# Second attention: the last of each batch's eight sums over heads moves from VectorE to GpSimd

## What was changed

For the unit i = 3, u = 1 of each batch, GpSimd makes the sum over 16 heads as four additions of halves (8, 4, 2 and 1 values for each of 64 queries), the first three into a new buffer `halves`, the last into `den`. They stand in GpSimd's program right before that unit's product. VectorE waits for the last of them in place of its reduction, and then takes the reciprocal as before. The other seven sums of a batch stay as they are.

```diff
+    LAST = U - 1, 1
...
+        halves = sb("halves", [P, HQ, 8])
...
+        summed, halved = sem("summed"), sem("halved")
...
+            def sums(b, i, u):
+
+                n = b * N + 2 * i + u
+                pool.wait_ge(e_ready, n + 1)
+                pool.wait_ge(rden_ready, n - DENS + 1)
+                e = ex[:, i % 2, HQ * u:HQ * (u + 1), :]
+                for m in (8, 4, 2, 1):
+                    last = den[:, (2 * i + u) % DENS, :].unsqueeze(2) if m == 1 else halves[:, :, 0:m]
+                    pool.tensor_tensor(last, e[:, :, 0:m], e[:, :, m:2 * m], ALU.add).then_inc(summed if m == 1 else halved, 1)
+                    if m > 1:
+                        pool.wait_ge(halved, 3 * b + (8, 4, 2).index(m) + 1)
+                    e = halves
+
...
                 for i in range(U):
                     for u in range(2):
+                        if (i, u) == LAST:
+                            sums(b, i, u)
                         probabilities(b, i, u)
...
                 den_n, rden_n = den[:, (2 * i + u) % DENS, :], rden[:, (2 * i + u) % DENS, :]
-                dve.tensor_reduce(den_n, ex[:, i % 2, HQ * u:HQ * (u + 1), :], AX.X, ALU.add)\
-                    .then_inc(den_ready, 1)
+                if (i, u) == LAST:
+                    dve.wait_ge(summed, b + 1)
+                    dve.sem_inc(den_ready, 1)
+                else:
+                    dve.tensor_reduce(den_n, ex[:, i % 2, HQ * u:HQ * (u + 1), :], AX.X, ALU.add)\
+                        .then_inc(den_ready, 1)
```

## What the kernel has to compute

```python
def _L1_xattn_ref(query, key, value, Wq, bq, Wk, bk, Wv, bv, Wo, bo):
    ...
    scores = jnp.einsum('bhqd,bhkd->bhqk', q, k) / jnp.sqrt(jnp.float32(D_K))
    probs = jax.nn.softmax(scores, axis=1)
    attn = jnp.einsum('bhqk,bhkd->bhqd', probs, v)
    ...
x = x + _L1_xattn_ref(_layernorm(x, axis=-1), ctx_1024, ctx_1024, ...)
```

## Where the time went without the edit

| | before |
|---|---|
| median of 3 runs | 1606.78 us (1605.56 to 1607.78) |
| profiled execution, own time | 1608.93 us |
| its span | 1607.1 us |
| TensorE matmul busy | 1381.1 us (86%) |
| VectorE busy | 1166.4 us (73%) |
| GpSimd busy | 1084.7 us (67%) |
| ScalarE busy | 941.7 us (59%) |
| maxima over heads, VectorE, L1237, 128 times | 153.0 us, mean 1195 ns |
| sums over heads, VectorE, L1251, 128 times | 154.6 us, mean 1208 ns |
| products, GpSimd, L1199, 128 times | 253.2 us, mean 1982 ns |

### Its profile

The page is one execution under the profiler, slowest core; times in us unless marked ns, Lnnn a source line. Parts: engine busy times, 40 slices in busy tenths (PEclk is TensorE's granted clock), DMA queues, the critical chain, the costliest instruction groups (busy, mean ns, idle before and its releaser), DMA issues. The chain is left out here.

```text
span 1607.1 us, 38278 instructions
## 1 busy us (share of the span) xinstructions
PE 1381.1 (86%) x12965; PEld 1155.6 (72%) x12994; DVE 1166.4 (73%) x2820; ACT 941.7 (59%) x2055; POOL 1084.7 (67%) x826
## 2 busy tenths in 40 slices
PE   2799999999858866989889898735999999999996
PEld 2577777777646644666666665435999999999996
DVE  4488888888948854999999999673555556655563
ACT  0588887887823335666666665372555555555553
POOL 3888888988225523767677777524777777777774
PEclk7799999999989987999999999767999999999998
DMA  5777777788210016545355464097777777778774
GB/s 198 161 190 213 187 189 209 174 204 222 87 33 0 0 46 131 126 107 124 102 113 118 98 135 84 15 384 263 210 216 212 206 214 217 212 207 229 211 203 113
DMA packets 115620, 255.71 MB, mean 159 GB/s; under 512 B 14880, under 2 KB 74528, under 8 KB 109280
## 3 DMA queue, kind: packets, MB, share of 16 engines
q1 hardware_dynamic: 74832, 151.32, 36.4%
q0 software_dynamic: 37440, 102.26, 23.1%
q10 hardware_dynamic: 3280, 1.25, 0.3%
HBM read 193.70 MB, written 61.08 MB: 159 GB/s over the span
## 5 line engine op out<-in xcount | busy, mean ns | idle before, releaser
L1199 POOL TENSOR_TENSOR c_pr<-c_ex,c_rden 128x1024 f32<-128x1024 f32 x128 | 253.2, 1982 | 130.4 <-DVE c_rden L1256 129.7
L2014 PE MATMUL e_ps_y<-e_w_high,e_hT 128*128 128x256 f32 x1248 | 231.5, 285 | 10.4 <-DMA e_w_low<-weights_low,low_at 10.0
L1998 PE MATMUL e_ps_h<-e_rowsT,e_w_high 128*128 128x256 f32 x1248 | 238.5, 284 | 1.7 <-DMA e_w_low<-weights_low,low_at 1.7
L1831 ACT ACTIVATE e_h<-e_ps_h,e_b_now 128x256 f32<-128x256 f32 x312 | 129.6, 466 | 168.6 <-PE e_ps_h L1998 153.8
L333 ACT ACTIVATE a_pr<-a_masked,a_nmx 128x256 f32<-128x256 f32 x512 | 216.9, 499 | 2.7 <-DVE a_nmx L484 2.7
L1889 POOL DMA_INDIRECT e_w_low<-weights_low,low_at x156 | 162.2, 1040 | 61.3 <-issue 36.0
L1998 PEld LDWEIGHTS e_ps_h<-e_rowsT,e_w_high 128*128 128x128 f32 x1248 | 200.9, 192 | 2.1 <-issue 2.1
L2014 PEld LDWEIGHTS e_ps_y<-e_w_high,e_hT 128*128 128x128 f32 x1248 | 191.0, 189 | 14.3 <-issue 13.9
L484 DVE CUSTOM_DVE_ANT_0 a_masked<-a_ps_s,a_mask_f 128x256 f32<-128x256 f32 x512 | 186.3, 420 | 6.8 <-PE a_ps_s L648 3.8
L1935 DVE TENSOR_TENSOR e_hT<-e_h,e_hT 128x512 fp32r<-128x512 f32 x156 | 108.1, 693 | 109.1 <-ACT e_hT L1839 108.1
L1237 DVE TENSOR_REDUCE c_mxb<-c_ps_s 128x64 bf16<-128x1024 f32 x128 | 153.0, 1195 | 46.6 <-PE c_ps_s L1361 43.8
(11 more groups left out here) (229 smaller groups left out, 3083.8 us busy)
## 6 DMA issues: line engine op xcount, KB each, us to landing
a_w_whole<-in_w SPq DMA_DIRECT2D x16, 1024.0 KB, 8.4
weights_low<-a_w_low SPq DMA_DIRECT2D x16, 1024.0 KB, 5.5
w<-in_w SPq DMA_DIRECT2D x8, 2048.0 KB, 22.5
a_k_stacked<-k_parts SPq DMA_DIRECT2D x96, 128.0 KB, 7.0
c_k_stacked<-k_parts SPq DMA_DIRECT2D x96, 128.0 KB, 4.4
k_parts<-a_k_parts SPq DMA_DIRECT2D x16, 384.0 KB, 8.3
q_parts<-a_q_parts SPq DMA_DIRECT2D x16, 384.0 KB, 8.9
a_q_stacked<-q_parts SPq DMA_DIRECT2D x16, 384.0 KB, 4.7
```

The costliest lines, as they stand in the source:

```text
L1199: pool.tensor_tensor(pr[:, i, :, qs].rearrange("p h q -> p q h"), ex[:, i % 2, qs, :], rden[:, (2 * i + u) % DENS, :].unsqueeze(2).to_broa ...
L1831: last = act.activation(h[:, p % 2, i, :], ps_h[:, f, :], ACT.Relu, bias=b1[:, f:f + 1])
L1998: last = pe.matmul(ps_h[:, f, :], w1_pair((w_high, w_low)[a], p)[:, c, P * (f % 2):P * (f % 2 + 1)], rowsT[b][:, c, :], start=c == 0 and ( ...
L2014: last = pe.matmul(ps_y[:, t, :], hT[a][:, p % 2, i, P * t:P * (t + 1)], w2_pair((w_high, w_low)[b], p)[:, i, :], start=p == 0 and t == 0 ...
```

## A guess before measuring

The prediction took VectorE to bound the kernel where the change acts. It summed 15 x 2.3 = 34.5 us and about 3.5 us for the last batch to +38 us, less a few us of waits: 1642 us, range 1629 to 1654.

## Timing with the edit

Slower: a run takes 2.5% more time than it did.

| | before | after |
|---|---|---|
| median | 1606.17 us (4 runs, 1605.45 to 1607.78) | 1647.87 us (4 runs, 1646.80 to 1648.19) |
| ratio | | 1.0252, 95% interval 1.0239 to 1.0265 |
| profiled execution, own time | 1608.93 us | 1648.08 us |
| its span | 1607.1 us | 1646.3 us |
| VectorE busy | 1166.4 us | 1147.6 us |

The change made the kernel slower by 41.7 us in the medians, 39.2 us between the two profiled spans. VectorE lost 18.8 us of work and GpSimd got 40.8 us more.

A forecast was written before the change was run, and what follows sets the result against it.

The forecast's parts named there:

- The reciprocal starts about 2.3 us later in every batch.: At each batch's edge, reciprocal near 831.5 instead of 829.19, behind 2.8 us of additions and 0.2 us of handing over.
- Maxima, shifts, scores and exponentials move with it; no second stall.: Behind the reciprocal, this work and GpSimd's product and bias additions move by the same amount, with little slack.
- a few us of short waits for scores that may vanish: VectorE's short waits for scores might vanish, taking a few us off the total of +38 us.
- About 3.5 us for the last batch.: In the last batch, where no maxima lie between, the change adds about 3.5 us.
- VectorE sets the pace; time given to or taken from VectorE should come through almost whole.: Where the change acts, VectorE bounds: two reductions fill 38.7 and 37.1 of 99 us, waits only 0.9 and 4.3.
- strongest way to the other side: At each batch's edge, GpSimd's sum is ready in time, saving 1.21 us 16 times: about 1588 us; faster given 2%.

## Looking back

### Why the prediction was right in its time, and where it was wrong

The main cause: in each batch VectorE waited for GpSimd's four additions instead of making a 1.21 us reduction, and everything behind it in VectorE's program came later. The wait was 3.39 us in the batch read (3.33 to 3.45 in the batches 1 to 13, counted from 0), the reciprocal came 2.22 us later, and 2.08 us of that stayed in an ordinary batch (27.72 against 25.64 us). With the additions left on GpSimd but VectorE making the sum itself, the kernel took 1608.66 us against 1608.13 of the kernel before. With the additions moved ahead of one product of GpSimd it took 1606.71 against 1608.13, and with only the last of the four left 1606.91. So it was not GpSimd's load, but how late in its program the result came against the moment when VectorE needed it.

- **"The reciprocal starts about 2.3 us later in every batch."** Right: 2.22 us. The four additions, put at 2.8 us and 0.2 us for handing over, ran in the trace after from 844.19 to 847.12, and the reciprocal began at 847.26. Their means were 1266, 731, 399 and 299 ns; the line through two other operations of GpSimd had given 1264, 727, 460 and 320. The Trainium skill, "GPSIMD Engine Reference", section 3.1, gives about 2.6 cycles of 1.2 GHz an element for an addition of two tensors. An estimate from it is 2.17 ns, and this trace agrees within 4%: (1266 - 731) / 256 = 2.09 ns between the two longest additions.
- **"Maxima, shifts, scores and exponentials move with it; no second stall."** Right for the order of the work: 2.08 of the 2.22 us stayed. The prediction's "a few us of short waits for scores that may vanish" was 0.17 us a batch: the sixth maxima of a batch waited 0.35 us before and 0.17 after. The short wait of the second maxima, 0.39 to 0.55 us, stayed as it was.
- **"About 3.5 us for the last batch."** Partly. The last reciprocal of all waited 5.36 us, since GpSimd ran behind there, and the last batch grew by 4.83 us. But 2.3 us of what had been lost up to that reciprocal was given back right behind it. There VectorE had waited 2.23 us for TensorE in the trace before, and now waited for nothing.
- **Not foreseen: three batches that lost 1.4 us more.** In the trace after, TensorE's granted clock fell to its lower level of 1.2 GHz for some us in three batches (7, 12 and 14), maxima there waited 1.54, 1.56 and 1.16 us for scores, and these batches grew by 3.5 us each instead of 2.1. In the trace before, the clock was full from 640 to 987 us; it fell again behind that, but no maxima between 640 and 1020 us waited over 0.59 us. That is some 4 us of the 39, about the difference to the 35 us forecast. That the rest fits so well is in part luck: the last batch lost 1.3 us more than forecast and later phases 1.3 us, while 2.3 us were given back.
- **"VectorE sets the pace; time given to or taken from VectorE should come through almost whole."** Wrong for the pace and for time taken from VectorE, and this was the prediction's faulty step, though it didn't touch the predicted time, which hangs on time given to VectorE. With that sum left out altogether, and nothing new on GpSimd, the kernel took 1607.30 us against 1607.19, no gain that the runs show. With the sum made twice on VectorE it took 1621.16. So before the change TensorE, with short waits for ScalarE, set the time from a batch's second maxima to its sixth (12.8 of a batch's 25.64 us), and VectorE ran only 0.17 us ahead of it. From 800 to 899 us VectorE was busy 93.0 us and TensorE's matmuls 88.0, and VectorE's waits of 4.3 us before the maxima looked like noise; they were the sign that another engine was as long. No run took work from VectorE in the other half of a batch, so whether it sets the time there isn't shown.
- **The "strongest way to the other side", 1588 us, was therefore never open.** It had GpSimd's sum ready in time and 16 x 1.21 us saved. Even with the sum free of cost that saving did not come. The best that the change could have reached is what it reached with the additions moved: no difference that the runs show.

In sum, of the span's 39.2 us: 13 batches of about 2.07 us are 26.8; the two clock falls among them 2.8; the first batch 2.8, the batch before the last 3.5 (with the third fall), the last 4.8; less 0.5 by which the phase's first reciprocal came earlier, less 2.3 given back at the end: 37.9. The other 1.3 us lie in later phases, where nothing was changed.

### What to carry to other kernels

Before moving work off a busy engine, ask two questions of the place itself. When would the helper deliver, in its own program order, against the moment the busy engine needs the result? And is a second engine nearly as long over the same stretch? If so, a saving buys nothing, while a delay costs nearly its whole length (here 0.96 of 1.12 us a batch): the price is not symmetric. Short waits of an engine that is "always busy" are the place to look: where they end on another engine's work, leaving out the piece altogether is a cheap run that shows the most a move can gain.

### What the runs showed of the hardware that was not expected

TensorE's granted clock fell in the middle of the phase, where it had been full before. Busy time and clock of the trace after by stretches (us; busy time with instruction counts of TensorE's matmuls, its weight loads, VectorE, ScalarE and GpSimd; then the granted clock, share and rate of DMA):

```profile
817.00:820.00 3.00, 1.13 (x5) 0.63 (x6) 1.85 (x3) 0.00 (x0) 1.96 (x4) 1.00 1.07 164
820.00:823.00 3.00, 3.00 (x24) 2.44 (x23) 2.84 (x4) 1.02 (x1) 3.00 (x5) 0.68 1.04 158
823.00:826.00 3.00, 2.83 (x29) 1.70 (x32) 2.81 (x6) 1.72 (x4) 2.84 (x3) 0.75 0.80 177
```

TensorE had been busy for only 1.13 of 3 us, waiting for the late maxima, and then the clock was 0.68 and 0.75 of full as means, a mix of the two levels (0.50 in each single us from 822 to 824). The same eight matmuls of the query projection took 3.44 us there and 1.97 us one batch later:

```profile
820.75 3.44 PE L1337 MATMUL c_ps_b<-c_xnT,c_wq 128*128 128x256 f32 x8
...
849.86 1.97 PE L1337 MATMUL c_ps_b<-c_xnT,c_wq 128*128 128x256 f32 x8
```

That batch had the same late maxima and kept the full clock, as did most others, so the idle time of TensorE alone doesn't tell which batch is hit. The traces of the kernel before and of the five experiments have falls as well, but only up to 646 us and from 987 us on, and none between.

One difference goes with this. From 660 to 980 us, TensorE's matmuls waited 1.78 to 1.89 us at a stretch for late maxima in every batch of the kernel after, and never as long as 0.9 us in the others. And where the clock first fell behind 987 us in the others, a wait of 1.56 to 2.17 us for maxima had ended at most 7 us earlier (in the trace before it ended at 988.06, and from 990 to 991 us the clock was 0.50). So the falls in the middle go with the change's longer stalls. That the stalls bring them about is not shown, and which of the late batches is hit stays open.
